# Sixteen extra 512-column matmuls at each batch of three sixteen-head attentions

**Profile.** The page is one execution under the profiler, slowest core; times in us unless marked ns, Lnnn a source line. Parts: engine busy times, 40 slices in busy tenths (PEclk is TensorE's granted clock), DMA queues, the critical chain, the costliest instruction groups (busy, mean ns, idle before and its releaser), DMA issues.

```text
span 1884.0 us, 26310 instructions
## 1 busy us (share of the span) xinstructions
PE 1648.3 (87%) x8448; PEld 1382.1 (73%) x8448; DVE 1271.1 (67%) x2517; ACT 963.4 (51%) x1837; POOL 267.9 (14%) x246
## 2 busy tenths in 40 slices
PE   6798696799699999779699996699999994999997
PEld 5687574689587787569577875488888883877876
DVE  6566788544466666757556767477777774777777
ACT  2353474433255555345277774366666661555553
POOL 4000112000211212000021100122222222112110
PEclk6797798755599999889699998699999996999999
DMA  5110220210000000021032100000000001111100
GB/s 132 34 46 1 80 111 22 47 55 1 34 17 17 33 0 0 1 51 52 1 125 78 45 22 0 0 1 1 1 1 1 1 34 54 49 56 54 47 22 22
DMA packets 24933, 63.61 MB, mean 34 GB/s; under 512 B 7059, under 2 KB 11127, under 8 KB 21623
## 3 DMA queue, kind: packets, MB, share of 16 engines
q1 hardware_dynamic: 24799, 62.32, 10.1%
q10 hardware_dynamic: 48, 0.20, 0.1%
HBM read 50.38 MB, written 1.27 MB: 27 GB/s over the span
## 4 chain that ended last, share of the span: by engine, by line
PE 81%; DVE 10%; issue 3%; ACT 2%; SPq 2%; POOL 1%; DMA 1%; DVEq 0%; POOLq 0%; ACTq 0%; PEldq 0%
PE psum L1044 14%; PE psum L1046 14%; PE psum L1045 14%; PE psum L1175 8%; PE psum L1343 6%; PE psum L1344 5%; PE psum L1345 5%; PE psum L1162 4%; PE psum L1258 4%; PE psum L1149 2%; PE psum L1151 2%; DVE xn L794 1%; SPq L371 1%; DVE hhl L1005 1%; PE psum L1111 1%
## 5 line engine op out<-in xcount | busy, mean ns | idle before, releaser
L1005 DVE TENSOR_TENSOR hhl<-psum,hhl 128x512 fp32r<-128x512 f32 x464 | 318.4, 686 | 94.9 <-ACT hhl L665 94.6
L1044 PE MATMUL psum<-xh,wl 128*128 128x512 f32 x720 | 289.1, 401 | 20.6 <-POOL wl L494 20.6
L1000 DVE TENSOR_TENSOR psum<-act_out,psum 128x512 f32<-128x512 f32 x256 | 178.1, 696 | 165.9 <-PE psum L1046 163.1
L1045 PE MATMUL psum<-xl,wh 128*128 128x512 f32 x720 | 287.3, 399 | 0.0
L1046 PE MATMUL psum<-xh,wh 128*128 128x512 f32 x720 | 286.9, 398 | 0.0
L653 ACT ACTIVATE act_out<-psum 128x512 f32<-128x512 f32 x256 | 153.4, 599 | 259.9 <-PE psum L1046 259.9
L665 ACT ACTIVATE hhl<-psum 128x512 fp32r<-128x512 f32 x464 | 274.7, 594 | 4.6 <-DVE psum L1000 4.6
L1343 PE MATMUL psum<-hhl,wl 128*128 128x512 f32 x464 | 188.2, 406 | 17.4 <-DVE hhl L1005 16.7
L1344 PE MATMUL psum<-hhl,wh 128*128 128x512 f32 x464 | 182.9, 394 | 0.0
L1345 PE MATMUL psum<-hhl,wh 128*128 128x512 f32 x464 | 181.1, 390 | 0.0
L1044 PEld LDWEIGHTS psum<-xh,wl 128*128 128x128 f32 x720 | 137.1, 190 | 54.6 <-issue 22.2
(11 more groups left out here) (236 smaller groups left out, 3246.6 us busy)
## 6 DMA issues: line engine op xcount, KB each, us to landing
shared<-comb_dram SPq DMA_DIRECT2D x25, 1024.0 KB, 4.7
wraw<-in_f_dram SPq DMA_DIRECT2D x16, 768.0 KB, 4.4
hhl<-qh SPq DMA_DIRECT2D x96, 64.0 KB, 2.0
wraw<-in_f_dram SPq DMA_DIRECT2D x9, 512.0 KB, 5.5
hhl<-ql SPq DMA_DIRECT2D x48, 64.0 KB, 2.0
wraw<-in_f_dram SPq DMA_DIRECT2D x8, 256.0 KB, 4.6
wraw<-in_xw_dram SPq DMA_DIRECT2D x1, 1024.0 KB, 7.8
shared<-in_xw_dram SPq DMA_DIRECT2D x1, 1024.0 KB, 11.3
```

The source lines that it names most:

```text
L1000: v.tensor_tensor(h_bank(f, k), act_out[k % 2][:], h_bank(f, k), ALU.mult).then_inc(f.hf_done, 1)
L1005: ins = v.tensor_tensor(hl[k % 4], h_bank(f, k), hh[k % 4].bitcast(f32), ALU.subtract)
L1044: mm(dst, ll, rh, start=start, stop=False)
L1045: mm(dst, lh, rl, start=False, stop=False)
```

**Timings so far.**

| | before |
| --- | --- |
| median of 3 runs | 1878.36 us (1875.46 to 1884.7) |
| the profiled execution, its own time | 1886.0 us |
| its span | 1884.0 us |
| TensorE (PE) busy | 1648.3 us, 87% |
| VectorE (DVE) busy | 1271.1 us, 67% |
| ScalarE (ACT) busy | 963.4 us, 51% |
| PE's share of the chain that ended last | 81% |
| granted TensorE clock, mean of the span | 0.885 of full speed |

**Reference program.**

```python
q, k, v = split_heads(ln(x) @ Wq + bq), split_heads(ctx @ Wk + bk), split_heads(ctx @ Wv + bv)
scores = where(mask, -1e15, einsum('bhqd,bhkd->bhqk', q, k) / sqrt(8))   # b=4, h=16, q=512, k=77
attn = softmax(scores, axis=-1)
o = einsum('bhqk,bhkd->bhqd', attn, v)
x = x + (merge_heads(o) @ Wo + bo)             # block 3 has no Wo, bo
```

**Patch.** In `turn`, ahead of the first transposes of each batch (k = 0, 16, 32, 48) and behind the wait for their bank, sixteen matmuls of 128x128 by 128x512 write the bank that the transposes then overwrite. Their operands are weights and rows that lie ready, and nothing reads their output. It is 64 matmuls for each of the three attentions, 192 in all.

```diff
+FILL = 16
...
                         if k >= 2:
                             pe.wait_ge(pt_done, 2 * NSTEP * l + k - 1)
+                        if k % 16 == 0:
+
+                            for _ in range(FILL):
+                                mm(bank(4 + k % 2), wqh[:, 0:P], xh[:, 0:512], start=True, stop=True)
                         for j in range(NCH):
                             ins = nc.tensor.transpose(bank(4 + k % 2)[0:CH, j * P:(j + 1) * P],
                                                       probs[t % 2][:, g, j * CH:(j + 1) * CH], ident[:])
```

**Outcome.**

| | before | with the change |
| --- | --- | --- |
| median of ten runs each | 1878.84 us (1875.46 to 1884.7) | 1915.17 us (1910.51 to 1928.02) |
| ratio, 95% interval | | 1.02 (1.0176 to 1.0224) |
| profiled execution, its own time | 1886.0 us | 1907.64 us |
| its span | 1884.0 us | 1905.9 us |
| PE busy | 1648.3 us | 1670.2 us |

The change makes the kernel 36 us slower by the medians, 21.9 us by the two profiled spans. The medians given for the experiments leave out disturbed executions.

What follows compares the result with a forecast made beforehand. The prediction took TensorE to bound the kernel where the change acts. Added matmuls of 44 us less 10 us of waits cost 34 us; less 46 us from the clock, that gave -12 us, 1866 us, range 1842 to 1912 us.

Steps and rivals of the forecast that it cites:

- Sixteen added matmuls take 3.6 us, and 192 take 44 us: In all three attentions, added 512-column matmuls cost about their full length, 0.227 us each under a full clock: 44 us.
- VectorE works on during the fill, so TensorE's waits for it should go: Behind the transposes after each fill, TensorE's waits of 0.42 and 0.92 us vanish: some 10 us over twelve batches.
- A fill with no stall behind it should keep the clock up: Fills keep the clock up or lift it in the same batch: 44 us in the second attention, about 2 in the first.
- The way to the other side: Second attention's clock stays at 0.50 or falls again; its fills cost up to 7 us each: 1915 us; chance of slower 0.29.

**Why the prediction was wrong.**

The prediction was 1866 us, 12 us less than before; the change measured 1915.17 us, 36 us more. The main cause of the slowdown: 192 matmuls were put on the path of an engine that had almost no idle time. Two of the four fills in each attention (a fill is sixteen of these matmuls in a row) stand ahead of the values matmuls, the matmuls with the values tile, for which VectorE waits. So they filled none of the idle time and kept the very waits at which TensorE's clock falls. In the first and third attention, where there was little clock to win, that cost 17.5 us each (120.2 against 102.7 us, with fills in these two alone against none in them). In the second the fills won back about what they cost (143.8 us against 145.4 before).

Point by point:

- Sixteen added matmuls take 3.6 us, and 192 take 44 us. Right at the high clock. The chain of the change has 3.72 us for a fill. With the waits taken away by a third buffer of the values tile, adding the fills lengthened the three attentions by 14.3, 14.9 and 14.6 us, 43.8 in all. The three fills of the second attention that began at the low clock took 5.46, 5.14 and 4.85 us from the first matmul to the last, against 3.99 us.
- VectorE works on during the fill, so TensorE's waits for it should go, some 10 us over twelve batches. This is the step that failed, and the next one failed with it. The waits of 0.42 and 0.92 us stood behind the fill unchanged, and VectorE's own wait grew from 1.76 to 5.49 us. Its next instruction was the product into the values tile, whose buffer is free only when the last values matmuls of two batches before are done; they are issued in the same step as the fill and behind it. TensorE's next scores wait in turn for that product. So the order is fill, values matmuls, product, scores, and a fill ahead of the values matmuls only makes the chain longer. The trace of before names this releaser on VectorE's own line; the prediction argued from TensorE's side of the wait alone. The waits also stand at two places in each attention, six in all and about 9 us, and not in each of the twelve batches.
- A fill with no stall behind it should keep the clock up: 44 us to be had in the second attention and 2 in the first. The sentence held, but its condition wasn't met. In the second attention the clock fell to 0.50 behind the waits after the second and the third fill. It rose during the third and the fourth, and only the fourth changed anything: at the place of the third it rose without a fill too. Time at 0.50 went from about 34 + 68 us to 34 + 31. With four fills of 14.5 us and the attention 1.6 us shorter, the clock gave 16 us and not 44. An estimate from the windows agrees: 62 us of the time left at 0.50 hold 273 matmuls, which at 8.1 per us would take 34, so 28 of the 44 us were not won. With the same sixteen matmuls moved behind the values matmuls, in the second attention alone, there was no wait and no fall, that attention took 107.0 us, and the kernel 1837.88 us against 1873.09 with them at the place of the change. The falls of the change came at 391 and 436 us, one for each batch of the second attention with the wait. The Trainium skill, "TensorE: Matmul & The Clock Gate", section "HAM oscillation — how this bites in real kernels", tells of a kernel whose wait recurs with every tile, so that each next tile starts at the low clock. The second attention agrees with that pattern, with waits of 0.72 and 1.23 us; in the first, with the same places and waits of 0.42 and 0.92 us, no fall came in the profiled execution of the change.
- The way to the other side was that the clock stays low or falls again behind each fill, so that nothing is won, with 1915 us. The clock did fall again behind two of the fills, but that this number is the measured one is luck. The terms given for it, fills at 3.6 us and in the second attention at up to 7 us, less 10 us of waits, add up to between 1912 and 1926 us. In fact no wait went, 16 us of clock were won in the second attention, and the first and third can lose about 3 us each to a fall of the clock on top of their fills' length: in the profiled execution of the change the third did, in the one with fills in these two alone both did (120.2 us with one fall each).

What the two profiled spans don't show: they differ by 21.9 us and the medians by 36. Of this, 5.4 us is the late start of the first attention in the trace of before. About 5.6 us more lie in that attention itself: in the trace of before it took 106.7 us, with a fall of the clock, where it took 102.7 in another execution that had no fills in it either, and in the trace of the change it took 118.6 us, with no fall, where it took 120.2 with one. The rest was not traced.

How much of the gain was never the fills' to bring is shown by the kernel without any: with a third values buffer and no added matmul it took 1813.97 us, since the clock then held 1.00 through 84 us of the second attention, which took 92.9 us.

**What to carry to other kernels.**

Before matmuls are added to bridge a wait, ask what the waiting engine waits for itself: if that is work of TensorE behind the place of the filler, the filler makes the wait start later and shortens nothing. Read the releaser on both sides of the wait, and put the filler behind the instruction that the other engine needs, or better, give that engine one more buffer. Where a clock falls, look for the short waits just ahead of the fall and take them away; a stage whose clock is high already pays for filler in full, here 14.5 us for four fills.

**What the runs showed of the hardware.**

Short waits were enough for a fall from 2.4 to 1.2 GHz: in the second attention gaps of 0.72 and 1.23 us, 6.05 us busy of 8, and the clock was at 0.50 from about 391 us on. They didn't bring one each time: gaps of 0.42 and 0.92 us left it at 1.00 in the first attention of the change (2.66 us busy of 4), and the same gaps in the third were followed by some 7 us at 0.50.

Once down in the second attention, the clock didn't come back though TensorE was busy 32.00 of 32 us, with matmuls of 36 and 308 columns and transposes at a granted clock of 0.50. It came back within the 16 matmuls of 512 columns of the fourth fill (0.50 up to 464 us, 1.00 from 468 us on). In the kernel of before it came back without a fill as well, about 3 us behind the three 512-column matmuls of a projection (0.69 in 408 to 412 us), and fell again at the waits that followed.

In the first and third attention, which have matmuls of an output projection in between, it came back after some 7 us with no 512-column matmul. The work of the second attention that didn't lift the clock held it at 1.00 for 84 us where it began there and no gap was longer than 0.3 us. Where exactly between these the chip decides was not settled here.
